# Softmax inverses stored word by word instead of turned on TensorE first

**Profiler page.** How to read it: one execution, slowest core, us unless ns; L and a number is a source line. 1 busy time by engine, 2 the same in 40 slices (tenths; PEclk the granted TensorE clock), 3 DMA queues, 4 the chain that set the end, 5 groups by cost and what they waited for, 6 DMA issues and landing times. The chain is left out here.

```text
span 3142.0 us, 48460 instructions
## 1 busy us (share of the span) xinstructions
PE 2904.0 (92%) x18038; PEld 1696.8 (54%) x18042; DVE 1876.9 (60%) x3656; ACT 1248.3 (40%) x2042; POOL 872.4 (28%) x743
## 2 busy tenths in 40 slices
PE   4889999969999889899999989989899999577999
PEld 3655555545455463455556567653355556346444
DVE  6558888742222267788884143347788885654222
ACT  3456666511111242466663122222466663523221
POOL 4325555400343024333332000004333342211000
PEclk8899999979999999999999999999999999888999
DMA  1147777514132112377764010012277774001111
GB/s 33 47 119 181 184 186 185 144 30 137 35 107 91 56 44 78 76 170 174 176 169 122 11 48 21 26 44 80 65 173 170 171 181 110 16 13 24 40 41 34
DMA packets 181035, 299.25 MB, mean 95 GB/s; under 512 B 86453, under 2 KB 108642, under 8 KB 178354
## 3 DMA queue, kind: packets, MB, share of 16 engines
q1 hardware_dynamic: 179938, 294.39, 35.9%
q10 hardware_dynamic: 864, 1.77, 0.2%
HBM read 120.52 MB, written 21.38 MB: 45 GB/s over the span
## 5 line engine op out<-in xcount | busy, mean ns | idle before, releaser
L1808 ACT ACTIVATE l2x_shared<-l2x_shared,l2x_a_low 128x1500 f32<-128x1500 f32 x112 | 173.1, 1546 | 150.5 <-DVE l2x_shared L1760 150.5
L1808 ACT ACTIVATE l1x_shared<-l1x_shared,l1x_a_low 128x1500 f32<-128x1500 f32 x112 | 173.1, 1546 | 149.0 <-DVE l1x_shared L1760 149.0
L1808 ACT ACTIVATE l0x_shared<-l0x_shared,l0x_a_low 128x1500 f32<-128x1500 f32 x112 | 173.1, 1546 | 136.0 <-DVE l0x_shared L1760 136.0
L2060 DVE TENSOR_TENSOR l0f_times_up<-l0f_gate,l0f_U 128x448 f32<-128x448 f32 x64 | 39.7, 621 | 238.3 <-PE l0f_U L1978 238.3
L1661 PE MATMUL l2x_a_S_ps<-l2x_kt,l2x_a_q 64*128 64x366 f32 (+1 forms) x896 | 173.3, 502 | 2.1 <-DMA l2x_a_q<-l2x_qa 1.1
L1661 PE MATMUL l1x_a_S_ps<-l1x_kt,l1x_a_q 64*128 64x366 f32 (+1 forms) x896 | 173.4, 503 | 0.6 <-DVE l1x_shared L1760 0.6
L1661 PE MATMUL l0x_a_S_ps<-l0x_kt,l0x_a_q 64*128 64x366 f32 (+1 forms) x896 | 172.5, 502 | 0.6 <-DVE l0x_shared L1760 0.5
L2029 ACT ACTIVATE l0f_gate<-l0f_G 128x448 f32<-128x448 f32 x72 | 39.1, 543 | 312.2 <-PE l0f_G L1973 312.2
L1353 POOL TENSOR_TENSOR l2x_q_straight<-l2x_q_straight,l2x_q_crossed 128x448 f32<-128x448 f32 x48 | 54.5, 1134 | 340.3 <-DVE l2x_q_crossed L1344 340.3
L1760 DVE TENSOR_SCALAR_CACHE_REDUCE l0x_shared<-l0x_a_S_ps 128x768 f32<-128x768 f32 x112 | 107.0, 956 | 40.9 <-PE l0x_a_S_ps L1661 40.6
L1760 DVE TENSOR_SCALAR_CACHE_REDUCE l1x_shared<-l1x_a_S_ps 128x768 f32<-128x768 f32 x112 | 106.9, 955 | 38.6 <-PE l1x_a_S_ps L1661 36.4
(11 more groups left out here) (686 smaller groups left out, 6526.8 us busy)
## 6 DMA issues: line engine op xcount, KB each, us to landing
l0x_space<-normed SPq DMA_DIRECT2D x192, 128.0 KB, 2.4
l1x_space<-normed SPq DMA_DIRECT2D x192, 128.0 KB, 2.3
l2x_space<-normed SPq DMA_DIRECT2D x192, 128.0 KB, 2.4
l0x_space<-l0x_a_blocks SPq DMA_DIRECT2D x186, 96.0 KB, 3.2
l1x_space<-l1x_a_blocks SPq DMA_DIRECT2D x186, 96.0 KB, 3.3
l2x_space<-l2x_a_blocks SPq DMA_DIRECT2D x186, 96.0 KB, 3.3
l0f_gu<-in_L_ffn_gu SPq DMA_DIRECT2D x36, 256.0 KB, 2.6
l0x_a_q<-l0x_qa SPq DMA_DIRECT2D x32, 224.0 KB, 3.7
```

Source lines behind the costliest of these rows:

```text
L1808: act.activation(p[:, n % 2], p[:, n % 2], ACT.Exp, bias=low[:, n % 2, 1:2], scale=-1.0, accum_out=den[:, b % 2, k:k + 1]).then_inc(exp_re ...
L2060: dve.tensor_tensor(h[0:hid, g], a[0:hid, g], U[0:hid, 0:V], ALU.mult).then_inc(up_done, 1)
```

**Timings so far.**

| what | value |
|---|---|
| time, median of 3 runs | 3154.63 us (3143.86 to 3230.84) |
| the profiled execution, its time | 3143.86 us |
| its span | 3142.0 us |
| TensorE busy with matmuls | 2904.0 us, 92% |
| VectorE, ScalarE, GpSimd busy | 1876.9, 1248.3, 872.4 us |
| mean granted TensorE clock | 0.96 of full speed |
| packets of all queues | 181035, of them 86453 under 512 B |
| turning of the inverses on TensorE (L1682) | 45 matmuls of 272 ns |
| their copy on ScalarE (L1823) | 45 copies of 249 ns |

**Reference program.**

```python
def _L0_xattn_ref(hidden_q, kv_c, Wq, w_kc_q, w_kc_kv, W_qr, W_kr, Wo):
    ...
    scores = jnp.einsum('bhsr,bhlr->bhsl', q_r, k_r)
    attn = jax.nn.softmax(scores, axis=-1)
    ctx_c = jnp.einsum('bhsl,bld->bhsd', attn, kv_r)
    ...
```

**Modification.** The inverses go from their 128 x 7 tile straight to the 7 x 128 array in DRAM, with the turning done by the store's addresses. The transpose, the copy, the tile of rows and two semaphores go. The store is issued behind the moves of the second group of the same sequence instead of ahead of the moves of the next. Two constant rows at the start are made longer or new, and nothing reads the added part.

```diff
@@ SyncE
                 def store_inverses(b):
 
-                    sp.wait_ge(rt_kept, b + 1)
-                    sp.dma_start(m.r_dram[b], rt[:]).then_inc(r_stored[b % 2], 16)
+                    j = b % 2
+                    sp.wait_ge(rden_ready, b + 1)
+                    sp.dma_start(m.r_dram[b].rearrange("k q -> q k"), rden[:, j],
+                                 allow_slow_non_contiguous=True).then_inc(r_stored[j], 16)
...
                 for b in range(B):
-                    if b > 0:
-                        store_inverses(b - 1)
                     move(sp, b, 0, range(4))
                     if b > 0:
                         fetch_inverses(b - 1)
...
                     move(sp, b, 1, range(4) if b + 1 < B else range(2))
+                    if b + 1 < B:
+                        store_inverses(b)
@@ TensorE
-                def turn_inverses(b):
-
-                    pe.wait_ge(rden_ready, b + 1)
-                    if b > 0:
-                        pe.wait_ge(c_kept, 2 * (b - 1) + 2)
-                    pe.transpose(C_ps[0:T, 1, 0:128], rden[:, b % 2], m.ident[:]).then_inc(rden_turned, 1)
-
...
                     if first == 0:
-                        if g == 1 and b + 1 < B:
-                            pe.wait_ge(rt_kept, b + 1)
...
                     turn(n)
-                    if k == 1 and b > 0:
-                        turn_inverses(b - 1)
@@ VectorE
                     if b > 1:
-                        dve.wait_ge(rden_turned, b - 1)
+                        dve.wait_ge(r_stored[b % 2], 16 * (b // 2))
                     dve.reciprocal(rden[:, b % 2], den[:, b % 2]).then_inc(rden_ready, 1)
@@ ScalarE
-                def keep_inverses(b):
-                    act.wait_ge(rden_turned, b + 1)
-                    if b > 0:
-                        act.wait_ge(r_stored[(b - 1) % 2], 16 * ((b - 1) // 2 + 1))
-                    act.copy(rt[:], C_ps[0:T, 1, 0:128]).then_inc(rt_kept, 1)
...
                     keep(n)
-                    if k == 1 and b > 0:
-                        keep_inverses(b - 1)
@@ setup
-    m.ones_row = st.sb("ones_row", [1, 128])
+    m.ones_row = st.sb("ones_row", [1, 512])
+    m.zeros_row = st.sb("zeros_row", [1, 512])
...
                 dve.memset(m.ones_row[:], 1.0)
+                dve.memset(m.zeros_row[:], 0.0)
```

More of the change, by code:

```diff
@@ L1453, in attend @@
         rden = st.sb(name + "rden", [128, 2, T])
-        rt = st.sb(name + "inverse_rows", [T, 128])
         pt = space[0:KP, 0:NP * C].rearrange("k (j o n) -> k j o n", j=NP, o=2)
@@ L1476, in attend @@
         rden_ready = st.sem(name + "rden_ready")
-        rden_turned = st.sem(name + "rden_turned")
-        rt_kept = st.sem(name + "rt_kept")
         pt_used = st.sem(name + "pt_used")
```

**Effect.** Run time went up by 1.3%.

The changed kernel takes 3189.66 us (median of 4 runs, 3174.65 to 3200.17) against 3153.15 us of the kernel before on the same chip (median of 4 runs, 3143.86 to 3230.84). The ratio is 1.0129, with a 95% interval from 1.0089 to 1.0169: slower by 1.3%, some 40 us. It goes by the fast runs alone, which leaves out 3230.84 us of the kernel before and a later 3478.8 us of the changed kernel.

The account below looks back on a forecast made before the run. The prediction took TensorE to set the pace in the three long-context attentions. Transposes removed gave -5 us, the store and ScalarE's copy nothing, longer constants well under 1 us: sum -5 us (-0.2%), forecast 3145 us, range 3127 to 3172 us.

Parts of the forecast that it names:

- What bounds the kernel: In the 16 sequences of the three long-context attentions, TensorE sets the pace without a real pause; VectorE and ScalarE follow its scores.
- the 5 us to be gained: In the three attentions, each 0.27 us transpose removed from TensorE, half hidden, saves 0.11 us; 45 come to 5 us.
- ScalarE's freed copy: ScalarE's copy of seven rows goes, but ScalarE waits over a microsecond per tile, so this gives nothing back.
- The landing of the store: The store of 896 separate 4-byte words should land in an estimated 4 to 6 us, long before the fetch reading them.
- The free time on SyncE: SyncE issues the store after the second group's moves, about 1423.67 us; next moves start at 1427.92 us, leaving 4.2 us free.
- The rival: Slow words hold rings or SyncE 12 us; next moves late, TensorE waits 6 us in 45 sequences: 3415 us; over 2% slower 0.12.

**Why the prediction was wrong.**

**The main cause.** The kernel became slower because each store of the inverses now writes 896 words of 4 bytes side by side into DRAM, 16 of them to each 64 bytes. Packed so, the store lands after 9.7 us at the median where the store of seven rows took 1.7 us. Other transfers are held back meanwhile, among them the moves of the probabilities, for which TensorE then waited 53.6 us in the profiled execution instead of 1.7 us. The same kernel with runs of 28 bytes in place of the words, which leaves the turning out, took 3145.93 us against 3146.47 us of before (ratio 1.0002); the kernel before with such a store added, its result unused, took 3191.46 us (ratio 1.0149, interval 1.0096 to 1.0203), like the changed kernel's 3189.66 us (1.0129, 1.0089 to 1.0169); and when the words lie 64 bytes apart, in a store beside that of the runs of 28 bytes, they land in 3.0 us and the kernel takes 3138.61 us (0.9967, 0.9951 to 0.9982).

**What bounds the kernel, and the 5 us to be gained: right.** The forecast was 0.11 us for each of 45 transposes. The tile that had the transpose lasts 3.54 us instead of 3.65 us, and without the stalls the three attentions take 1172.2 us instead of 1177.5 us. The time of the whole kernel does not settle it: of the kernels without stalls, the one with the runs of 28 bytes alone has a ratio of 1.0002, and those that store words 512 and 64 bytes apart beside them have 0.9985 and 0.9967. The forecast of 3145 us is these 5 us taken from 3150 us, a base that the prediction does not name. It said that ScalarE's freed copy would give nothing back; the 5.3 us are no more than the transposes explain.

**The landing of the store: the step that failed.** The prediction took the fetch, 448 pieces of 256 bytes in 3.1 us, doubled the pieces, and estimated 4 to 6 us. That sized a write by a read, and by the number of pieces alone. For words with 64 bytes each it would even have been too long, at 3.0 us. What it left out is where the pieces land. At 16 words to 64 bytes it took 7.4 to 11.7 us. That the inverses are then fetched later is not what cost: with the words stored beside the rows and never read, the ratio was 1.0149 all the same.

**The free time on SyncE: a test of the wrong resource.** The prediction set the store against 4.2 us of SyncE's queue, and so put what it does to other transfers at nothing. SyncE spent 0.58 us on it and had 1.1 us to spare behind it, in the sequence with the stall. What counted was what the DMA engines had to finish, for all transfers and both queues. In the stall shown, TensorE waited 5.75 us for moves issued ahead of the store: 190 of their 192 completions were in by 1374.7 us and the last two came at 1380.6 and 1382.0 us, with those of the words. Issued from ScalarE's queue, at a time when moves were still running, the words cost more: the kernel took 3270.0 us (1.0389, 1.0366 to 1.0411).

**The rival: the right direction, the wrong size and partly the wrong way.** The way to the other side that the prediction named held that slow words make the moves land late, but only the next moves, and at 6 us in each of 45 sequences, for 3415 us. In the changed kernel TensorE's matmuls waited for moves in 18 places, 53.6 us together, and most of that, 40 us, for the group issued ahead of the words. The slack between the landing of the moves and their use absorbed the rest; in one sequence of the kernel before, the last completion came at 1425.3 us and TensorE's first matmul on them at 1429.5 us. The stalls also brought the clock to its lower level of 1.2 GHz for 47.8 us within the attentions, at an estimated 25 us more of TensorE's work, which the rival had not counted. The chance of 0.84 for no change of over 2% came true at 1.3%, but for another reason than the one given: the stalls happened to be short of 2%. The range was set around -5 us and ended at 3172 us.

Of the Trainium skill's lines, one bears on the failed step. DMA: Bandwidth & Descriptors, "Specifications", says that below 512 bytes a transfer does a read-modify-write. By that alone every word would be dear, yet 896 words 64 bytes apart cost nothing that the time shows. The runs put the price on several such writes into the same 64 bytes, or into a smaller piece, as no distance between 8 and 64 bytes was run. That a read and write-back of the shared piece is what they wait for would fit, and no trace here shows it.

**What to carry to other kernels.**

Don't let a transfer's addresses do a transposition if that means single words side by side in DRAM: 896 of them took 9.7 us, where 0.27 us of TensorE and 0.25 us of ScalarE had turned them. If words must be scattered, give each 64 bytes for itself (3.0 us for 896 words), or let each write be a run of several words (2.0 us for 128 runs of 28 bytes). And check a new transfer against everything that the DMA engines carry at that time, also what was issued before it or on another queue, not only against the free time of the engine that issues it.

**What else the runs showed of the hardware.**

- A few completions can come long after the others: 2 of 192 completion records of one set of moves came 6 to 7 us after the other 190, and with the words on ScalarE's queue 16 of 192 came 6 to 8 us after the other 176. One late record is enough to hold the waiting engine.
- Rows of words 64 KB apart land in 16.9 us, against 9.7 us at 512 bytes and 9.1 us at 8768 bytes apart, with the same sharing of each 64 bytes. The kernel takes 3412.09 us (1.0828, 1.0807 to 1.0850). What it is about 64 KB stays open.
- Single words with sharing that land in 4.7 us cost this kernel nothing that its trace shows (the attentions take 1172.2 us, as with words that share nothing), and those that land in 9 us cost 20 us or more: the price does not grow in proportion to the landing. In one sequence of the kernel before, the moves were in 4.2 us before TensorE needed them, which leaves room for a short delay.
